# Splitting GpSimd's coefficient product of each expert unit into two halves of 256 columns

## What was changed

Each unit's product on GpSimd is issued as two instructions over 256 columns, each of which signals. The signal's count is therefore doubled wherever it is waited for. The down product of a unit of experts, which is made of two matmuls over 256 columns, waits for the first half before the first and for the second half before the second; the shared unit's waits for both.

```diff
                     if d >= 2:
-                        sp.wait_ge(s["hid_ready"], m * UNITS + 2 * d - 2)
+                        sp.wait_ge(s["hid_ready"], 2 * (m * UNITS + 2 * d - 2))
                     elif not first(m):
-                        sp.wait_ge(s["hid_ready"], m * UNITS - 3 + 2 * d)
+                        sp.wait_ge(s["hid_ready"], 2 * (m * UNITS - 3 + 2 * d))
...
                 other = wide if n < PAIRS else k_shared.broadcast_to([P, CT])
-                nc.gpsimd.tensor_tensor(hid[:, side(m, n), :], gu[:, side(m, n), :], other, ALU.mult)\
-                  .then_inc(s["hid_ready"], 1)
+                for p in range(2):
+                    own = slice(p * HT, (p + 1) * HT)
+                    nc.gpsimd.tensor_tensor(hid[:, side(m, n), own], gu[:, side(m, n), own], other[:, own], ALU.mult)\
+                      .then_inc(s["hid_ready"], 1)
...
                 if others(m, n) is not None:
-                    dve.wait_ge(s["hid_ready"], others(m, n))
+                    dve.wait_ge(s["hid_ready"], 2 * others(m, n))
...
-                pe.wait_ge(s["hid_ready"], m * UNITS + n + 1)
+                done = 2 * (m * UNITS + n)
                 half, q = divmod(n, DOUBLES)
                 if n == PAIRS:
+                    pe.wait_ge(s["hid_ready"], done + 2)
                     last = mm(bank(5), swd[:, :], hid[:, side(m, n), :], start=False, stop=True, skip_group_check=True)
                 else:
                     for p in range(2):
+                        pe.wait_ge(s["hid_ready"], done + p + 1)
                         last = mm(bank(5)[:, half * HT:(half + 1) * HT], wd[:, 2 * q + p, :], hid[:, side(m, n), p * HT:(p + 1) * HT],
                                   start=(n == 0 and p == 0), stop=False, skip_group_check=True)
```

## The computation

```python
def _L0_ffn_ref(hidden_states, router_w, e_bias, Wg, Wu, Wd, SWg, SWu, SWd):
    ...
    topk_idx, topk_w = _route(x, router_w, e_bias)      # 8 of 64 experts
    coef = jnp.zeros((T, E), topk_w.dtype).at[jnp.arange(T)[:, None], topk_idx].add(topk_w)
    g = jnp.einsum('th,ehi->tei', x, Wg)
    u = jnp.einsum('th,ehi->tei', x, Wu)
    h = jax.nn.silu(g) * u * coef[:, :, None]
    moe_out = jnp.einsum('tei,eih->th', h, Wd)
    shared = jax.nn.silu(x @ SWg) * (x @ SWu) @ SWd
    return (moe_out + shared).reshape(orig_shape)
```

## The kernel as it stood

| what | value |
|---|---|
| time, median of 3 (lowest to highest) | 1000.83 us (999.39 to 1003.78) |
| profiled execution, its time | 1001.29 us |
| its span | 999.4 us |
| mean granted TensorE clock | 0.916 of full speed |
| TensorE matmul busy | 897.6 us (90%) |
| VectorE busy | 725.5 us (73%) |
| GpSimd busy | 566.8 us (57%) |
| product of line 768, 128 units | 165.2 us busy, 236.9 us idle before |
| down matmuls of line 1907 | 140.6 us busy, 0.8 us idle before |

### Its profile

How to read it: one execution, slowest core, us unless ns; L and a number is a source line. 1 busy time by engine, 2 the same in 40 slices (tenths; PEclk the granted TensorE clock), 3 DMA queues, 4 the chain that set the end, 5 groups by cost and what they waited for, 6 DMA issues and landing times. The chain is left out here.

```text
span 999.4 us, 32104 instructions
## 1 busy us (share of the span) xinstructions
PE 897.6 (90%) x13470; PEld 721.4 (72%) x13470; DVE 725.5 (73%) x1818; ACT 480.0 (48%) x899; POOL 566.8 (57%) x516
## 2 busy tenths in 40 slices
PE   3489558999999999999999988999999999998786
PEld 2377546778878887778877866778787777787454
DVE  5776675876867667676769655878888878787565
ACT  2234323323232322323232216888888888886752
POOL 3588842334343433434365555867777777776773
PEclk9655556999999999999999997999999999998988
DMA  9212108342222222222233420000000000000001
GB/s 252 51 26 60 23 1 162 100 119 64 80 73 67 82 71 67 74 77 69 84 88 106 128 65 1 3 4 3 3 3 4 3 3 4 3 3 3 2 1 43
DMA packets 46530, 51.81 MB, mean 52 GB/s; under 512 B 22163, under 2 KB 37300, under 8 KB 46388
## 3 DMA queue, kind: packets, MB, share of 16 engines
q1 hardware_dynamic: 43472, 48.78, 18.5%
q10 hardware_dynamic: 2916, 1.01, 0.6%
HBM read 48.20 MB, written 1.57 MB: 50 GB/s over the span
## 5 line engine op out<-in xcount | busy, mean ns | idle before, releaser
L768 POOL TENSOR_TENSOR ex<-ex,xn 128x512 f32<-128x512 f32 x128 | 165.2, 1291 | 236.9 <-DVEq L1475 111.5
L1907 PE MATMUL ps<-ex,wd 128*128 128x256 f32 x512 | 140.6, 397 | 0.8 <-DVE xT L1462 0.6
L1022 ACT ACTIVATE thcb<-ps 128x512 f32<-128x512 f32 x132 | 77.5, 597 | 78.3 <-PE ps L1874 68.8
L1447 DVE SCALAR_TENSOR_TENSOR ex<-thcb,ps 128x512 f32<-128x512 f32 x132 | 90.6, 686 | 26.6 <-ACT thcb L1022 19.4
L850 POOL TENSOR_TENSOR wd<-wd,a_sum 128x512 f32<-128x512 f32 x64 | 66.7, 1044 | 71.9 <-DVE a_sum L1580 71.7
L1874 PE MATMUL ps<-xnT,wg 128*128 128x256 f16 x768 | 105.8, 274 | 1.1 <-DVE ex L1447 1.0
L1874 PE MATMUL ps<-xnT,wu 128*128 128x256 f16 x768 | 105.6, 274 | 0.0
L856 POOL TENSOR_TENSOR wu<-encC,wu 128x1024 f16<-128x1024 f32 x44 | 93.8, 2144 | 13.3 <-ACT encC L1104 13.3
L1965 PE MATMUL ps<-wg,M 128*128 128x128 f16 x1536 | 99.0, 223 | 2.0 <-DVE wg L1549 2.0
L1965 PEld LDWEIGHTS ps<-wg,M 128*128 128x128 f16 x1536 | 93.9, 100 | 6.8 <-DVE wg L1549 2.4
L1821 PEld LDWEIGHTS ps<-eb,encC 128*128 128x128 f16 x3072 | 86.7, 98 | 14.1 <-DVE eb L1319 7.3
(11 more groups left out here) (338 smaller groups left out, 1851.2 us busy)
## 6 DMA issues: line engine op xcount, KB each, us to landing
xn<-coef_rows SPq DMA_DIRECT2D x128, 256.0 KB, 3.9
thcb<-in_L_ffn_Wg SPq DMA_DIRECT2D x8, 256.0 KB, 3.5
thcb<-in_L_ffn_Wu SPq DMA_DIRECT2D x8, 256.0 KB, 3.7
wd<-in_L_ffn_Wd SPq DMA_DIRECT2D x2, 1024.0 KB, 10.9
xtok<-in_x SPq DMA_DIRECT2D x4, 256.0 KB, 6.6
thcb<-in_ctx SPq DMA_DIRECT2D x2, 512.0 KB, 11.7
wu<-in_L_xcond_attn_wq SPq DMA_DIRECT2D x2, 512.0 KB, 11.2
wu<-in_L_xcond_attn_wk SPq DMA_DIRECT2D x2, 512.0 KB, 10.9
```

What stands on the lines that cost most here:

```text
L768: nc.gpsimd.tensor_tensor(hid[:, side(m, n), :], gu[:, side(m, n), :], other, ALU.mult)\
L1022: nc.scalar.activation(th[:, side(m, n), :], bank(side(m, n)), ACT.Tanh, scale=0.5 / WSCALE)\
L1447: V.scalar_tensor_tensor(ga[:, :], th[:, side(m, n), :], 1.0, bank(side(m, n)), add, mul)\
L1907: last = mm(bank(5)[:, half * HT:(half + 1) * HT], wd[:, 2 * q + p, :], hid[:, side(m, n), p * HT:(p + 1) * HT], start=(n == 0 and p == 0) ...
```

## On the chip

Run time stayed within half a per cent, down by 0.4%.

The changed kernel took 997.17 us (median of 12 runs, 993.30 to 1001.58) and the kernel before, beside it, 1001.45 us (12 runs, 997.74 to 1004.10). Two later sets of the same two kernels gave 0.9987 (0.9965 to 1.0010) and 1.0007 (0.9988 to 1.0026), so a good part of the first 4 us is not the kernel's own.

What follows compares the result with a forecast made beforehand. The prediction took TensorE to bound the kernel between about 170 and 595 us. GpSimd's extra work nearly absorbed, waits free, up to 0.8 us saved and 0.7 lost: within 1 us of zero, so 1000.8 us, range 998.0 to 1004.0.

Steps and rivals of the forecast that it cites:

- A half takes 0.72 us, a unit 1.45 us, and the idle GpSimd absorbs it: GpSimd's products: 0.18 us more per unit, 24 us over 132 units, nearly all absorbed by 237 us of earlier idle time.
- The extra 128 waits cost nothing: TensorE's sequencer: waits already satisfied leave no gap between matmuls in the timeline, so they were put at nothing.
- At most 0.8 us can come from the earlier first half: TensorE's down products: of 1.6 us waiting for the product, at most about 0.8 saved; the shared unit needs both halves.
- VectorE's own waits for the product, 2.0 us in four places, grow by 0.7: VectorE's waits for GpSimd's product: each of four grows by up to 0.2 us, 0.7 in all.
- The sum is within 1 us of zero: Whole kernel: gains at TensorE's down products and losses in VectorE's waits nearly cancel; chance 0.86 of staying within 0.5%.
- A longer product beside VectorE's steps might hold TensorE: Beside VectorE's recurrence steps: 0.05 us per unit, 6.6 us over 132, giving 1007.4 us; slower by over 0.5%: chance 0.09.

## Review

### Why the prediction was wrong

The forecast was 1000.8 us in a range of 998.0 to 1004.0, no change that can be seen. The first measurement was 997.17 us against 1001.45. Two things make up these 4 us. The main cause that belongs to the kernel is that five VectorE operations, which share no data with GpSimd's product, waited for it inside their own duration, and wait for half of it now: 1.55 us. With 0.30 us from the earlier first half and 0.15 us lost at the last unit the trace gains 1.70 us, and so does a fit over 129 runs at equal clock. The rest, some 2.6 us, did not come again: further sets of the same two kernels gave ratios of 0.9987 and 1.0007, and the kernel before alone had medians from 998.0 to 1001.5 us in four sets. That this rest is the granted clock is likely and not shown, since the clocks of the first set of before are not listed. The gain of 1.70 us alone would have left the forecast in its range (999.1 us); it took the rest, which did not come again, to bring the time below it.

**"A half takes 0.72 us, a unit 1.45 us, and the idle GpSimd absorbs it": right.** Measured 0.73 us a half and 1.42 us a unit. GpSimd was busy 20 us more (24 forecast), and the last units still ran at 4.35 us a pair.

**"The extra 128 waits cost nothing": right.** With whole products and two waits for each down product, no unit moved by over 0.04 us apart from where GpSimd and VectorE met.

**"At most 0.8 us can come from the earlier first half": right, and near.** It gave 0.42 us, at one place near 514 us, where GpSimd was late with a product: that place is 0.30 us shorter than before, and 0.12 us longer with halves but a single wait for both. All else stayed. The last shared unit gave back 0.15 us, as forecast.

**"VectorE's own waits for the product, 2.0 us in four places, grow by 0.7": wrong, a misread view.** These four waits were not for the product: the operation needs the product of two units back, which had long ended. The same four waits last 0.60, 0.60, 0.60 and 0.25 us in both traces, and after the change the view names TensorE's up product as what ended them. Only a fifth wait, near 514 us, grew, from 0.15 to 0.28 us.

**"The sum is within 1 us of zero": wrong.** The step that failed is the list of who waits for the product: the sum counts TensorE's down products and VectorE's semaphore waits, and puts VectorE operations that share no data with the product at nothing. I took the list from the view of waits, which knows semaphores. A VectorE operation that finds the port to SBUF (the on-chip memory), which it shares with GpSimd, taken by a product shows as busy, only longer. So the weight split of 1.75 us beside a median of 0.69 was in the trace, and so were four routing operations of 0.87 to 1.32 us that take 0.16 to 0.29 alone; TensorE's waits behind them were in the view too, under VectorE's name. Halving the product made each of the five 0.5 us shorter, 2.7 us in all; others now meet the second half and got longer, and 1.55 us reached the kernel (0.54 at the weight split, 1.01 at the four). This is shown from four sides: halves for just the five units that met such an operation gave 1.53 us; halves for all 127 others gave nothing in the last routing stretch (0.26 us longer, as with whole products whose signal counts 2); quarters for the five gave 2.88 us, a part of it because two operations now came ahead of the product; and the whole product held back by one wait until VectorE was done gave 0.78 us at the weight split.

**"A longer product beside VectorE's steps might hold TensorE": the right neighbours, the wrong sign.** A VectorE operation that meets the product waits for one instruction of it (0.73 us and not 1.27) and not for all of it (1.42 us). The longer product does cost something, where a later operation meets the second half, but less than the shorter hold gives.

The Trainium skill says this on its page "SBUF — State Buffer", section "SBUF: two separate sides": the read and write ports that VectorE and GpSimd share are an exclusive lock, which whoever starts first holds for its whole instruction. On VectorE's side it concerns operations in a two-port mode, or with two SBUF inputs against a GpSimd operation that reads SBUF. The traces agree, but for about 0.15 us at the end: a 0.69 us operation that started 0.05 us behind a product of 1.27 took 1.75 us, where a wait for the product's recorded end would make 1.90. Operations with one operand in PSUM (the matmuls' result memory) kept to 0.69 us all through, though many ran beside a product, as this line of before shows (minimum, median, maximum in ns):

```profile
L1453 DVE TENSOR_TENSOR ex<-ex,ps x132: 686/686/690, 169.3 to 592.6; 128x512 f32<-128x512 f32 x132
```

**The range was too narrow for one set.** It was drawn from three runs within 4 us. Runs of one program followed the mean granted clock, by 0.61 us for each 0.001, and it went from 0.908 to 0.923 in the kernel before. The ratio of 0.9964 still lies within the 0.5% to which the forecast gave a chance of 0.86.

What stays open: where the clock falls. The trace of before has a fall to half (1.2 of 2.4 GHz) near 216 us, which costs 1.57 us; the trace of the change has none there, but one near 430 us, which costs 1.41. In these rows (stretch, its length, then busy time and number of instructions of TensorE, its weight loads, VectorE, ScalarE and GpSimd, then the granted clock, DMA share and GB/s) before reads

```profile
208.00:212.00 4.00, 3.39 (x26) 2.44 (x25) 3.46 (x10) 1.65 (x5) 1.96 (x2) 1.00 0.29 68
212.00:216.00 4.00, 4.00 (x68) 3.55 (x67) 3.54 (x12) 0.29 (x1) 1.89 (x2) 0.82 0.40 116
216.00:220.00 4.00, 4.00 (x24) 2.90 (x23) 1.24 (x4) 0.77 (x3) 0.45 (x2) 0.75 0.95 237
```

and after

```profile
208.00:212.00 4.00, 3.39 (x34) 2.70 (x33) 3.37 (x11) 1.56 (x4) 2.39 (x4) 1.00 0.05 10
212.00:216.00 4.00, 4.00 (x70) 3.37 (x68) 3.14 (x9) 0.65 (x2) 1.49 (x3) 1.00 0.61 145
216.00:220.00 4.00, 4.00 (x31) 3.15 (x30) 1.50 (x7) 1.59 (x4) 1.41 (x2) 1.00 0.89 220
```

TensorE was as busy in both ahead of the fall, 3.39 of 4 us. Whether the change moves these falls or only chance does was not settled: 17 of 36 runs of the change were at 0.911 to 0.912, and 21 of 93 of before at 0.908 to 0.912. If that is no chance, the change gives back by the clock some of what it gains; its second and third set, at 0.9987 and 1.0007, would fit that.

### What to carry to other kernels

Ahead of a change to a GpSimd operation, look for VectorE operations that take longer than others of their form, and at what GpSimd was doing then: such a wait is in no list of waits. Where they meet, split the GpSimd instruction there (0.54 us gained at one place with halves, 0.81 with quarters) or hold it back until VectorE is through (0.78 us), and leave the other units whole; then look which operations meet the later pieces. Where a view of waits names an engine, see in the kernel's text what count the instruction needs: the view can name a signal that was not needed. Where a gain is smaller than the spread of the runs, compare the starts of the same instructions in two traces, which agreed to 0.02 us here, and the times of runs at equal granted clock.

### What the runs showed of the hardware that was not expected

Who gets the port is decided by hundredths of a microsecond. With GpSimd 0.05 us ahead, VectorE's operation took 1.75 us and GpSimd's 1.27; with both starting at the same 0.01 us, VectorE's took 0.68 and GpSimd's 1.81. In three variants that left that unit's product whole, but let its signal count by 2 or 4, both engines started in the same 0.01 us there, and the place gained 0.78 us with nothing split. Why the product came later in them was not looked into.

A GpSimd instruction over 128, 256 and 512 columns took 0.46, 0.73 and 1.27 us, so by their durations each further instruction costs 0.19 us (2 x 0.73 - 1.27; 2 x 0.46 - 0.73). Instructions in a row overlap by some 0.04 us, and 128 further ones made GpSimd's products 18.9 us longer in all (184.1 and not 165.2), 0.15 us each. With GpSimd off the path, that is a cheap price for a shorter hold.
